# Merging 512 edges by three long VectorE instructions, rows stored in long packets: a four-layer graph network on one core

**Profiler page.** The page is one execution under the profiler, slowest core; times in us unless marked ns, Lnnn a source line. Parts: engine busy times, 40 slices in busy tenths (PEclk is TensorE's granted clock), DMA queues, the critical chain, the costliest instruction groups (busy, mean ns, idle before and its releaser), DMA issues.

```text
span 3612.4 us, 37201 instructions
## 1 busy us (share of the span) xinstructions
PE 2467.8 (68%) x10376; PEld 1305.8 (36%) x10524; DVE 1868.8 (52%) x4048; ACT 1073.6 (30%) x2573; POOL 1610.1 (45%) x1664
## 2 busy tenths in 40 slices
PE   0333444641132787985774599999999999994398
PEld 0001000210000243442221366666666666663144
DVE  3798999410010414123003177777777777774610
ACT  0683888200000001011000244444444444442101
POOL 0578777777773003000000666666566566563000
PEclk6556555786576988998997799999999999997697
DMA  9996900773143602325994588888888888884151
GB/s 383 377 335 235 359 16 4 275 265 118 66 182 137 258 0 73 109 73 184 321 329 161 156 251 251 250 250 250 249 249 253 248 251 252 247 252 127 43 174 56
DMA packets 466771, 728.60 MB, mean 202 GB/s; under 512 B 70351, under 2 KB 340736, under 8 KB 466668
## 3 DMA queue, kind: packets, MB, share of 16 engines
q1 hardware_dynamic: 389492, 611.92, 49.4%
q0 software_dynamic: 65680, 109.05, 11.7%
q10 hardware_dynamic: 11496, 6.49, 0.6%
HBM read 444.96 MB, written 282.31 MB: 201 GB/s over the span
## 4 chain that ended last, share of the span: by engine, by line
PE 51%; DVE 19%; POOL 11%; DMA 10%; issue 5%; ACT 1%; ACTq 1%; DVEq 0%; SPq 0%; POOLq 0%
POOL adj_d L514 10%; DVE G L1263 8%; DMA G<-adj_d 8%; PE PS L581 8%; PE PS L751 6%; PE PS L780 5%; PE PS L775 5%; PE PS L807 5%; PE PS L809 5%; PE PS L808 5%; DVE G L1264 4%; PE PS L774 2%; PE PS L759 2%; PE PS L842 2%; PE PS L724 1%
## 5 line engine op out<-in xcount | busy, mean ns | idle before, releaser
L508 POOL DMA_INDIRECT G<-tab_sv,src_e x784 | 745.6, 951 | 482.9 <-PE PS L581 284.0
L514 POOL DMA_INDIRECT adj_d<-D,place x782 | 771.9, 987 | 349.2 <-issue 224.8
L1263 DVE SCALAR_TENSOR_TENSOR G<-PS,G 128x256 bf16<-128x256 f32 x782 | 347.2, 483 | 70.0 <-ACT G L1050 69.7
L1468 DVE TENSOR_TENSOR_SCAN RB<-mring,RB,PS 128x512 f32<-128x512 bf16 x196 | 251.5, 1283 | 132.0 <-PE PS L780 128.5
L550 POOL DMA_INDIRECT run_d<-V,head_i x25 | 24.0, 959 | 579.0 <-ACT V L1136 571.6
L984 ACT ACTIVATE OSF<-PS 128x512 f32<-128x512 f32 x392 | 212.8, 595 | 220.5 <-PE PS L581 220.5
L775 PE MATMUL PS<-VT 128*128 128x128 f32 x1568 | 273.6, 276 | 0.0
L624 PE MATMUL PS<-OSF,onesb 3*128 3x512 bf16 x200 | 101.1, 611 | 234.1 <-DVE G L1264 132.5
L1448 DVE TENSOR_TENSOR_SCAN HTx<-PS,HTx,D 128x512 f32<-128x512 f32 x196 | 250.4, 1278 | 0.0
L1453 DVE TENSOR_TENSOR_SCAN ST<-PS,ST,M 128x512 f32<-128x512 f32 x196 | 250.2, 1276 | 0.0
L759 PE MATMUL PS<-G,V 128*128 128x512 f32 x350 | 200.7, 665 | 67.3 <-DMA G<-adj_d 59.9
(11 more groups left out here) (326 smaller groups left out, 4232.8 us busy)
## 6 DMA issues: line engine op xcount, KB each, us to landing
G<-adj_d SPq DMA_DIRECT2D x350, 512.0 KB, 5.8
frac_d<-OSF SPq DMA_DIRECT2D x196, 512.0 KB, 3.5
adj_d<-RB SPq DMA_DIRECT2D x7, 12800.0 KB, 74.1
run_d<-RB SPq DMA_DIRECT2D x4, 12992.0 KB, 82.8
VT<-run_d SPq DMA_DIRECT2D x196, 256.0 KB, 3.4
mring<-cut_d SPq DMA_DIRECT2D x196, 128.0 KB, 3.3
HTx<-seg_d SPq DMA_DIRECT2D x196, 128.0 KB, 3.5
OSF<-cnt_d SPq DMA_DIRECT2D x42, 512.0 KB, 3.5
```

The costliest lines, as they stand in the source:

```text
L508: pool.indirect_dma_start(dest, None, table, bass.IndirectOffsetOnAxis(ap=idx, axis=0)).then_inc(done, 16)
L514: pool.indirect_dma_start(adj_d, bass.IndirectOffsetOnAxis(ap=place[:, 2 * w + k:2 * w + k + 1], axis=0), pay[:, w, k, :], None).then_inc( ...
L1263: v.scalar_tensor_tensor(junk[:, w % 2, k, :], PS[:, bank, c], off_f[:, 2 * w + k:2 * w + k + 1], wrow[:, s, c], ALU.is_equal, ALU.mult, a ...
```

**Old kernel.**

| | before |
|---|---|
| time, median of 3 (lowest to highest) | 3628.55 us (3614.29 to 3637.01) |
| profiled execution | 3614.22 us, its span 3612.4 us |
| TensorE busy | 2467.8 us (68%) |
| VectorE busy | 1868.8 us (52%) |
| ScalarE busy | 1073.6 us (30%) |
| GpSimd busy | 1610.1 us (45%) |
| DMA, whole span | 728.60 MB, 202 GB/s in the mean |

**Task.**

```python
deg = segment_sum(w, col, num_segments=N)          # w = edge_weight, and 1 for a loop per node
norm = deg_inv_sqrt[row] * w * deg_inv_sqrt[col]
out  = segment_sum(norm[:, None] * (x @ W)[row], col, num_segments=N) + b      # layer 1
neigh_sum = segment_sum(h[edge_src], edge_dst, num_segments=n_dst)             # layers 0 and 3
```

**Change tried.** A pair of windows is merged by three VectorE instructions: one compares both halves of both windows with the row of keys (1024 elements per partition), one multiplies the result by the row of weights (1024), one sums both in runs of 256 (2048). ScalarE no longer takes part, and issues only the loads of the rows. 128 pairs instead of 66 come ahead of the other preparation. The rows are ordered so that each partition stores 896 neighbouring elements (1792 bytes) instead of seven runs of 128 (256 bytes each); for this the edge weights are loaded a second time in that order.

```diff
-PA = 66
+PA = 128
-        noff = big[:, TR:2 * TR]
...
+        sums = [big[:, TR:TR + 4 * PC], M2[:, :, :, :].rearrange("p a b c -> p (a b c)"), HT[:, 0:4 * PC]]
...
+        w_row = mring[:, :, :].rearrange("p a b -> p (a b)").bitcast(f32)[:, 0:TR]
...
+            sp.dma_start(w_row[0:whole, :], a["edge_weight"][0:whole * TR].rearrange("(p e) -> p e", e=TR)).then_inc(wrl, 16)
+            sp.dma_start(w_row[whole:whole + 1, 0:E - whole * TR], a["edge_weight"][whole * TR:E].rearrange("(o e) -> o e", o=1)).then_inc(wrl, 16)
...
             def unzip_pass():
-                sp.wait_ge(summed, NW)
-                sp.wait_ge(counted, NP)
+                sp.wait_ge(summed, NP)
...
@@ GpSimd, scatter @@
-                                pool.wait_ge(summed, min(w // 2 * 2 + 2, NW))
-                                pool.wait_ge(counted, w // 2 + 1)
+                                pool.wait_ge(summed, w // 2 + 1)
...
@@ TensorE @@
-                last = nc.tensor.transpose(PS[:, 4 + b // 4, (b % 4) * P:(b % 4 + 1) * P], off_f[:, b * P:(b + 1) * P], ident[:, :])
+                last = nc.tensor.transpose(PS[:, 4 + b // 4, (b % 4) * P:(b % 4 + 1) * P], off_f[:, b:b + (P - 1) * EB + 1:EB], ident[:, :])
...
-                        pe.wait_ge(summed, 2 * j - 6)
+                        pe.wait_ge(prod, j - 3)
...
@@ ScalarE, merge @@
-                for j in range(start, stop):
-                    s, ws = j % 2, range(2 * j, min(2 * j + 2, NW))
-                    act.wait_ge(keyed, j + 1)
...
-                    nc.scalar.activation(wrow[:, s, :], PS[:, WBANK[j % 4], :], ACT.Copy).then_inc(wcopy, 1)
...
-                        nc.scalar.activation(apart[:, w % 2, :], PS[:, KBANK[j % 4], w % 2 * WIN:(w % 2 + 1) * WIN], ACT.Abs, bias=noff[:, 2 * w:2 * w + 1]).then_inc(far, 1)
...
-                        last = nc.scalar.activation(apart[:, w % 2, :], apart[:, w % 2, :], ACT.Relu, bias=1.0, scale=-1.0, accum_out=pay[:, w, 0, 1:2])
...
+                for g in range(start // 2, stop // 2):
+                    if g + 4 < -(-NP // 2):
+                        act.wait_ge(keyed, 2 * g + 2)
+                        row_load(g + 4)
...
-                    act.dma_start(row_d[m, k, :].rearrange("(b p e) -> p b e", p=P, e=TILE), pieces[:, m, k, :].rearrange("p (b e) -> p b e", e=TILE)).then_inc(rowst, 16)
+                    act.dma_start(row_d[m, k, :].rearrange("(p c) -> p c", p=P), pieces[:, m, k, :]).then_inc(rowst, 16)
...
@@ VectorE, merge @@
+                def equal(j):
...
+                    v.tensor_tensor(T[:, 1, :, :, :], rows(KBANK[j % 4], n), keys, ALU.is_equal).then_inc(eqd, 1)
+                def product(j):
...
+                    v.tensor_tensor(T[:, 0, :, :, :], T[:, 1, :, :, :], rows(WBANK[j % 4], n), ALU.mult).then_inc(prod, 1)
+                def total(j):
...
+                    v.tensor_reduce(pay[:, 2 * j:2 * j + n, :, :].rearrange("p w k u -> p u (w k)"), T.rearrange("p u (x e) -> p u x e", e=WIN), AX.X, ALU.add).then_inc(summed, 1)
...
+                equal(start)
+                equal(start + 1)
                 for j in range(start, stop):
+                    if j > start:
+                        total(j - 1)
+                    product(j)
+                    if j + 2 < stop:
+                        equal(j + 2)
+                total(stop - 1)
...
-                        for k in range(2):
-                            v.scalar_tensor_tensor(junk[:, w % 2, k, :], PS[:, bank, c], off_f[:, 2 * w + k:2 * w + k + 1], wrow[:, s, c], ALU.is_equal, ALU.mult, accum_out=pay[:, w, k, 0:1])
-                        v.tensor_scalar(junk[:, w % 2, 2, :], PS[:, bank, c], off_f[:, 2 * w + 1:2 * w + 2], 0.0, ALU.is_equal, ALU.add, accum_out=pay[:, w, 1, 1:2]).then_inc(summed, 1)
```

More of the change, by code:

```diff
@@ L192, in build @@
         off_f = big[:, 0:TR]
-        noff = big[:, TR:2 * TR]
-        junk = big[:, 2 * TR:2 * TR + 3 * WIN].bitcast(bf16).rearrange("p (s k c) -> p s k c", s=2, k=3)
-        wrow = big[:, 2560:2560 + 2 * PC].rearrange("p (s c) -> p s c", s=2)
-        apart = big[:, 3584:3584 + 2 * WIN].rearrange("p (s c) -> p s c", s=2)
+        sums = [big[:, TR:TR + 4 * PC], M2[:, :, :, :].rearrange("p a b c -> p (a b c)"), HT[:, 0:4 * PC]]
         pieces = HT[:, 0:3 * TR].bitcast(bf16).rearrange("p (m k c) -> p m k c", m=3, k=2)
         rest = HT[:, 3 * TR:4 * TR]
+        w_row = mring[:, :, :].rearrange("p a b -> p (a b)").bitcast(f32)[:, 0:TR]
         adj = big[:, 0:4 * 2 * CW].rearrange("p (s c u) -> p s c u", s=4, u=2)
@@ L237, in build @@
         rld = [sem(f"rld{k}") for k in range(4)]
-        wcopy = sem("wcopy")
-        far = sem("far")
-        counted = sem("counted")
+        eqd = sem("eqd")
+        prod = sem("prod")
+        wrl = sem("wrl")
         summed = sem("summed")
@@ L349, in _ @@
                 sp.dma_start(tile[FULL - nfull * P:FULL - nfull * P + 1, nfull, 0:REST], a[name][FULL * TILE:E].rearrange("(o e) -> o e", o=1)).then_inc(eld, 16)
+            whole = E // TR
+            sp.dma_start(w_row[0:whole, :], a["edge_weight"][0:whole * TR].rearrange("(p e) -> p e", e=TR)).then_inc(wrl, 16)
+            sp.dma_start(w_row[whole:whole + 1, 0:E - whole * TR], a["edge_weight"][whole * TR:E].rearrange("(o e) -> o e", o=1)).then_inc(wrl, 16)
             def fill(j):
@@ L627, in _ @@
             merge(0, PA)
-            pe.wait_ge(summed, 2 * PA)
+            pe.wait_ge(prod, PA)
             pe.wait_ge(ldw, 16 * 20)
@@ L664, in _ @@
             pe.wait_ge(hsr, 1)
-            pe.wait_ge(summed, NW)
+            pe.wait_ge(prod, NP)
             turn_nodes(lambda b: H[:, b, :])
             def first_pass():
-                pe.wait_ge(summed, NW)
-                pe.wait_ge(counted, NP)
+                pe.wait_ge(summed, NP)
                 pe.wait_ge(tre, state["tr"])
@@ L1039, in merge @@
             def merge(start, stop):
-                for j in range(start, stop):
-                    s, ws = j % 2, range(2 * j, min(2 * j + 2, NW))
-                    act.wait_ge(keyed, j + 1)
-                    if j >= 2:
-                        act.wait_ge(summed, 2 * j - 2)
-                    nc.scalar.activation(wrow[:, s, :], PS[:, WBANK[j % 4], :], ACT.Copy).then_inc(wcopy, 1)
-                    if j >= 1:
-                        act.wait_ge(counted, j)
-                    for w in ws:
-                        nc.scalar.activation(apart[:, w % 2, :], PS[:, KBANK[j % 4], w % 2 * WIN:(w % 2 + 1) * WIN], ACT.Abs, bias=noff[:, 2 * w:2 * w + 1]).then_inc(far, 1)
-                    for w in ws:
-                        act.wait_ge(far, w + 1)
-                        last = nc.scalar.activation(apart[:, w % 2, :], apart[:, w % 2, :], ACT.Relu, bias=1.0, scale=-1.0, accum_out=pay[:, w, 0, 1:2])
-                    last.then_inc(counted, 1)
-                    if s == 1 and j // 2 + 4 < -(-NP // 2):
-                        row_load(j // 2 + 4)
+                for g in range(start // 2, stop // 2):
+                    if g + 4 < -(-NP // 2):
+                        act.wait_ge(keyed, 2 * g + 2)
+                        row_load(g + 4)
             act.wait_ge(rowsd, 1)
@@ L1171, in _ @@
             v.memset(hd_i[:, :], -1)
+            v.memset(w_row, 0.0)
             v.memset(w_t[:, :, :], 0.0).then_inc(cleared, 4)
@@ L1217, in _ @@
             step(v.tensor_copy(place[:, :], off_f[:, 0:NT]))
-            step(v.tensor_scalar(noff, off_f, -1.0, None, ALU.mult))
-            step(parts(1, w_t.rearrange("p b e -> p (b e)")))
+            dve.wait_ge(wrl, 32)
+            step(parts(1, w_row))
             dve.wait_ge(rowt, 1)
@@ L1251, in merge, with shaped @@
             def merge(start, stop):
-                for j in range(start, stop):
[L1254 to L1261, removed]
-                        for k in range(2):
-                            v.scalar_tensor_tensor(junk[:, w % 2, k, :], PS[:, bank, c], off_f[:, 2 * w + k:2 * w + k + 1], wrow[:, s, c], ALU.is_equal, ALU.mult, accum_out=pay[:, w, k, 0:1])
-                        v.tensor_scalar(junk[:, w % 2, 2, :], PS[:, bank, c], off_f[:, 2 * w + 1:2 * w + 2], 0.0, ALU.is_equal, ALU.add, accum_out=pay[:, w, 1, 1:2]).then_inc(summed, 1)
+                def shaped(j):
+                    n = min(2 * j + 2, NW) - 2 * j
+                    T = sums[j % 3].rearrange("p (u x) -> p u x", u=2)[:, :, 0:n * PC]
+                    return n, T, T.rearrange("p u (w k e) -> p u w k e", w=n, k=2)
@@ new lines, in rows @@
+                def rows(bank, n):
+                    return PS[:, bank, 0:n * WIN].rearrange("p (w e) -> p w e", w=n).unsqueeze(2).to_broadcast([P, n, 2, WIN])
+                def equal(j):
+                    n, _, T = shaped(j)
+                    keys = off_f[:, 4 * j:4 * j + 2 * n].rearrange("p (w k) -> p w k", k=2).unsqueeze(3).to_broadcast([P, n, 2, WIN])
+                    dve.wait_ge(keyed, j + 1)
+                    if j >= 3:
+                        dve.wait_ge(summed, j - 2)
```

(9 more changed lines are left out.)

**Effect.** Slower: a run takes 2.1% more time than it did.

The changed kernel takes 3697.9 us (median of 10 runs, 3682.19 to 3715.81) beside 3617.24 us for the kernel before (10 runs, 3613.93 to 3637.01). The ratio of the mean times is 1.0212, with a 95% interval from 1.0184 to 1.024: about 77 us slower (81 us by the medians). The profiled execution took 3691.17 us, its span 3689.0 us, against 3614.22 and 3612.4.

A forecast was written before the change was run, and what follows sets the result against it. The prediction took VectorE's last merge, at 1015 us, to hold back the read-back of all 175 tiles until 1325 us, against 1227: +97 us, 3628.6 to about 3724. It predicted 3722 us, range 3680 to 3760.

The forecast's parts named there:

- The step: Prediction's reasoning on merging, row stores and scatters: about 4.5 us per pair, merging from 68 us, GpSimd ending near 1110.
- the read-back's end: End of reading the 175 matrix tiles back after the last merge: forecast at 1325 us, against 1227 before.
- the start of merging: VectorE's first merging, after the shorter row stores: forecast near 68 us, not 111.
- the 196 pairs: VectorE's merging of all window pairs with the three long instructions: forecast at about 880 us.
- the preparation between them: Other preparation between the two parts of the merging: forecast at 67 us, as before (274 to 341).
- its start and tiles together: Read-back after merging's forecast end at 1015 us: tiles start at about 1020 and take 305 us, until 1325.
- The base: Time of the kernel before, to which the forecast added its loss: 3628.6 us.
- the sum: Forecast's total for the whole kernel: +97 us, from 3628.6 to about 3724, with 3722 us predicted.
- The loss itself: Time the change was forecast to add through the later read-back, what follows being unchanged: 97 us.
- price of 1.74 us per tile: Read-back cost per tile, from 50 tiles in 87 us before; for 175 tiles it gave 305 us.
- The rival that was priced: VectorE overlap makes a pair 3.6 us, merging ends near 840, total some 3612 us; no separate chance given.

**Why the prediction was right, and the size of its terms.**

**The outcome and its cause.** The kernel became 77 us slower (ratio 1.0212), because VectorE needs 4.46 us to merge 512 edges with the three long instructions where it needed 2.42 us with six short ones. Its last merge moved from 656.3 to 1000.1 us, and only behind the last merge can the 175 tiles of the matrix be read back. They take about 304 us, with the DMA full but for a pause of some 14 us, so that the read-back ended at 1304 us instead of 1226. Before, merging ended so early that 125 of the 175 tiles were read while GpSimd was still scattering, and GpSimd's end decided. That is why only 78 of the 344 us by which merging ended later reached the time.

**Two limits, in every kernel measured.** The last copy of the read-back starts about 304 us after VectorE's last merge, or about 100 us after GpSimd's last scatter (the last scatter's landing of 14 us, and 50 tiles), whichever is later. The two constants were read from the first two rows of this table; the other four rows test them:

| kernel | last merge ends | last scatter starts | merge + 304 | scatter + 100 | last copy starts |
|---|---|---|---|---|---|
| before | 656 | 1126 | 960 | 1226 | 1226 |
| changed | 1000 | 1107 | 1304 | 1207 | 1304 |
| old merging, long row stores | 653 | 1100 | 957 | 1200 | 1201 |
| new merging, short row stores | 1050 | 1154 | 1354 | 1254 | 1351 |
| new merging, 66 pairs first | 1002 | 1126 | 1306 | 1226 | 1305 |
| new merging, sum halved | 793 | 1100 | 1097 | 1200 | 1200 |

Figures are us from the profiles, rounded. The later limit lies within 3 us of the last copy in each of the four. The strongest evidence is the last row. With the counts left out of the third instruction VectorE finished 207 us earlier, but the kernel fell only by 106 us, to 3591.91 us; there the other limit took over.

**Why the long instructions are slower.** The step said that a VectorE instruction costs 1.04 ns per element and 0.16 us besides, and a pair about 4.5 us with overlap. That was right: 1225 ns for 1024 elements, 2284 ns for 2048, and 4.46 us a pair. With the sum cut to 1024 elements a pair took 3.4 us, so the elements of the third instruction were paid for as the step has it. The old form sent 6 x 256 = 1536 elements per partition through the engine, because comparison, multiplication and sum were one pass and ScalarE counted half of the matches. The new form sends 1024 + 1024 + 2048 = 4096. It saved time per element (1.58 ns per element of a pair before, 1.09 ns after) and paid with 2.7 times the elements. The old form also wrote bf16 where the new one writes fp32; whether that matters was not tried. The Trainium skill, "VectorE: DVE Perf Modes", section "The perf-mode tier table (the rule you actually need)", says that `tensor_tensor` in fp32 and `tensor_reduce` in any form run at one element per cycle. The trace agrees that all three long instructions have one price per element: the sum takes 1.22 us for 1024 elements and 2.29 us for 2048, or 1.04 ns for each further element, and the comparison 1.23 us for 1024. The same page of the Trainium skill, in its section "The TRN2 errata — SBUF-src ops pay a fixed extra latency per instruction", advises tiles of 512 elements or more so that a fixed cost is spread. The trace agrees that there is a fixed cost (the same two durations of the sum leave about 0.15 us for it), and shows that spreading it does not pay when it multiplies the elements.

**The long row stores.** The step said that with shorter row stores merging starts near 68 us instead of 111. VectorE's first merging instruction started at 63.3 us instead of 114.0 (TensorE's first row for it at 62.3 instead of 111.5): six stores that kept ScalarE's queue for 8.8 us each (median) and took up to 34.7 us to land now keep it for 0.7 us and land within 12.3 us. With these stores and the old merging the kernel took 3603.67 us beside 3625.14, so the change holds a gain of 21 us that its merging hides.

**GpSimd's end.** The step said that its scatters mostly keep their pace and end near 1110 us. The last one started at 1107.2 us, and their end was off the path. (The forecast counts 784 scatters; the rows have 782, still 1.29 us each.) With 66 instead of 128 pairs ahead of the preparation they ended at 1125.8 us, and the kernel took 3695.58 us, the same.

**What was mis-sized.** The forecast was 3722 us, 24 us over the measured 3697.9. The largest part lies in the read-back's end, forecast at 1325 us and measured at 1304. Five of these 21 us are the start of merging, forecast too late. Eight are the 196 pairs, taken at 880 us, which took 872 us: 128 x 4.46 ahead of the preparation and 67.5 x 4.46 behind it, as the last pair is half a pair. Two are the preparation between them (65 us for 67). Six are the read-back, which took 304 us from the last merge, for the 310 us of its start and tiles together. The base also stood at 3628.55 us, the median of three runs, where ten runs gave 3617.24. And the sum did not close: the two ends of the read-back, 1325 and 1227, differ by 98 us, which on 3628.6 makes 3727 and not 3724 or 3722. The loss itself, forecast at 97 us, was 77.

**Where it was luck.** That the read-back came out so near, 304 us for 310, is luck: two errors cancel. Its price of 1.74 us per tile is 87 us over 50 tiles, and these 87 us hold the landing of the first tile. In the kernel before:

```profile
1125.98 14.21 DMA adj_d<-D,place
1140.61 6.19 DMA G<-adj_d
```

From the end of that landing, 1146.8 us, to the last copy at 1225.8 us the other 49 tiles come 1.61 us apart, and in the changed kernel 108 copies fall in the 177 us from 1127 to 1304, 1.64 us apart. So the 175 tiles were priced some 18 us too high. Against that, no term of the sum held the pause of some 14 us at the end of the scatters, which the changed kernel passes through in the middle of its read-back: 4.6 us to the first copy, 174 x 1.64 = 285 us, and 14 us make the 304.

**The rival that was priced.** A pair at 3.6 us through better overlap would have hidden the read-back. Neighbouring instructions overlap by about 0.1 us, where this rival needed 1.1 us out of the 4.74 of a pair. With a pair at about 3.4 us (the halved sum) the kernel did end at GpSimd's limit, as the rival has it, but its price was too small: it gave 16 us, GpSimd's earlier end, and the last scatter then started 26 us earlier (1099.8 for 1126.0), with the kernel faster than before by 0.8%, or 28 us.

**What to carry to other kernels.**

When an engine is off the critical path, find the next thing that waits for its end, and price the work that this releases: here 304 us of transfers could be hidden behind another engine only as long as merging ended by about 900 us (an estimate: GpSimd's limit of 1207 us in the changed kernel, less 304). Before many short instructions are replaced by a few long ones, count the elements that pass through the engine, not the instructions: for 512 edges, six fused instructions of 256 elements at 0.40 us each (with ScalarE making two of the eight sums beside them) beat three separate passes of 1.2, 1.2 and 2.3 us. Where a change has two parts, time each alone; the long row stores would have been kept with a gain of 21 us.

**What the runs showed that was not expected.**

A store from ScalarE's queue with 896 runs of 256 bytes occupied that queue for 8.8 us (median of six), one with 128 runs of 1792 bytes for 0.7 us, both with the zeroing in flight; in the other three kernels with long rows it was 1.1 to 1.2 us. Of the 49 us by which the last store landed earlier, 26 are its earlier issue (44.5 us instead of 70.6) and 22 its shorter way from there to the landing (12.3 us instead of 34.7). Issues by line, before and then after (min/median/max in ns, first and last start):

```profile
L1061 ACTq DMA_DIRECT2D row_d<-HTx x6: 408/8782/10847, 41.8 to 70.6; - x6
```

```profile
L1048 ACTq DMA_DIRECT2D row_d<-HTx x6: 364/728/875, 41.0 to 44.5; - x6
```

At the end of the scatters there is a pause of some 14 us in every kernel. Where nothing else ran, it is the landing of the last scatter (14.21 us before the change, 14.01 us with the old merging and long row stores, 14.18 us with the halved sum). In the changed kernel the reads of `adj_d` were in full flow then, and a tile of theirs stood for 18.6 us, from 1107.91 us, while the rate fell to 177 GB/s over 20 us. The two other kernels with full-length long instructions show the same at their last scatter, with a tile of 19.6 us (short row stores) and one of 17.9 us (66 pairs first). In the changed kernel 63 tiles had been copied when it began, so the tiles being read belong to the third of the seven chunks, and the program waits there only for the scatters that touch this chunk, not for the last one. Why it takes so long, and why it holds the reads back, was not tried and stays open.

A small load queued behind large ones can become a wait as soon as something else gets faster: with the long row stores and the old merging, which then started 47 us earlier, the preparation stood 51.9 us for the 1.65 us load of `prev_i`, which SyncE issues behind the zeroing.
